# Reordering the work within one step of a software-pipelined attention loop, on TensorE, ScalarE and VectorE

## The chip, the cores and the metric

The kernel runs on one NeuronCore of a Trainium2 chip. The metric is the device time of one execution in microseconds (us), and the median of several runs is compared. TensorE is called PE below, VectorE DVE, ScalarE ACT, GpSimd POOL, and SyncE, which issues the DMAs, SP. All arithmetic that matters here is in float32.

## The reference, cut to what matters

The input is a residual stream of 2 sequences of 1024 tokens by 128 features. First comes a Mamba block (a scan over the tokens), then six transformer layers. Only the six layers are touched by the change:

```python
for i in range(6):
    x = attn_layer(shift_tokens(x), Wqkv[i], q_scale[i], k_scale[i], Wo[i]) + x
    x = ffn_layer(shift_tokens(x), ln_g[i], ln_b[i], W1[i], b1[i], W2[i], b2[i]) + x

def attn_layer(x, Wqkv, qs, ksc, Wo):          # 16 heads of 64, windows of 32 tokens
    q, k, v = jnp.split(x @ Wqkv, 3, -1)
    q = l2norm(q) * qs
    k = l2norm(k) * ksc
    q = q * cos * scale + rotate_half(q) * sin * scale
    k = k * cos / scale + rotate_half(k) * sin / scale
    out = local_attention(q, k, v)             # softmax over this window and the one before
    return out @ Wo
```

## The kernel before, in words

The core runs the Mamba block for the first 360 us and then the transformer block, which is one long loop written out in full. Its unit of attention work is a tile: 256 tokens of one pair of heads in one sequence and one layer. There are `NSTEPS = 384` tiles (6 layers x 2 sequences x 8 head pairs x 4 groups of 256 tokens), and the loop has `NSTEPS + PHASE = 416` steps. `PHASE` is 32, the tiles of one layer and one sequence.

Every engine has its own instruction stream, and in each of them the same loop over `n` is written out. A tile takes nine steps to pass through the pipeline, so at step `n` an engine works on several tiles of different age:

- tile n: PE `project` (q and k in one PSUM bank, L994, then v, L1000), ACT `squares` (L1155, of q and k) and `copy_v` (L1174), DVE `norms` (L1256, the sums of the squares)
- tile n-1: DVE `tables` (L1275, L1277, products with the rotary tables, out of the same PSUM bank), and for an even n `clamp_pair` (L1263) for the tiles n-2 and n-1
- tile n-2: POOL `rotate` (L1366, L1367, and L1371, the multiplication with the inverse norms RN)
- for an odd n: ACT `norm_pair` (L1109, L1112) makes RN for the tiles n-3 and n-2
- tile n-4: PE `qk_transposed` (L980), ACT `copy_qk` (L1148)
- tile n-5: PE `scores` (mask L943, products L948), DVE `least` (L1232), ACT `exponents` (L1122)
- tile n-6: PE `p_transposed` (L1011), ACT `copy_p` (L1164)
- tile n-7: PE `values` (L966), DVE `normalise` (L1244, L1247)
- tile n-8: PE `out_transposed` (L930), ACT `copy_out` (L1137)

The order on each engine within a step is the order of the calls in its loop, and a wait on a semaphore holds up everything behind it on that engine. Two waits matter most here. `out_transposed(n)` writes a part of PSUM bank 3, and ahead of it stands `wait(pe, oT, m)` with m = n-8: the `copy_out` of the step before must have read that part. `squares(n)` waits with `act.wait_ge(qk_ps, n + 1)` for the first four matmuls of `project(n)` in the same step.

In 7 of the 32 steps of a phase (from the second phase on) PE has other work behind `p_transposed`: the output projection at u = 6 and 9 (u is n modulo 32), the mean at 7 and 11, the variance at 8 and 12, and the whole feed-forward part at 15. In the phases of the second sequence POOL scales the rotary tables of the next layer in four steps (u = 20 to 23, L1349, L1356).

Of the kernel before, what the change touches and what calls it, by code (L numbers as in the profile page):

```python
# [44 lines left out]
def wait(eng, sem, value):  # L45

    if isinstance(value, int) and value <= 0:
        return
    eng.wait_ge(sem, value)


def load_set(nc, act, k):

    act.add_instruction(mybir.InstLoadActFuncSet(name=nc.get_next_instruction_name(), act_func_set_id=k))  # L54
# [707 lines left out]
def transformer_block(nc, d, keep):  # L762
    with ExitStack() as ctx:  # L763
# [156 lines left out]
        def _(pe):  # L920
            def out_transposed(n):
                m = n - 8
                if not 0 <= m < NSTEPS:
                    return
                wait(pe, pr, min(n - 5, NSTEPS))
                wait(pe, oT, m)
                pe.wait_ge(on, m + 1)
                for k in range(2):
                    src = ON[:, m % 2, :, :].rearrange("p (k h) d -> p k (h d)", k=2)[:, k, :]
                    mm = nc.tensor.transpose(ps[:, 3, (1 + k) * P:(2 + k) * P], src, ident[:])  # L930
                mm.then_inc(oT_ps, 1)

            def scores(n):
                m = n - 5
                if not 0 <= m < NSTEPS:
                    return
                b, l, i, s, par = place(m)
                if m == 0:
                    pe.wait_ge(s_ones, 2)
                wait(pe, pr, m)  # L940
                wait(pe, oT, m - 3)
                for h in range(2):
                    nc.tensor.matmul(ps[:, 3 + h, 0:P], identb[:], MASKB[:, int(s == 0), h, :], start=True, stop=True)  # L943
                pe.wait_ge(qkT, m + 1)
                for slot in range(2):
                    for h, quad in spread_tiles:
                        c0 = PAD + s * STEP + window(slot, quad) * WIN
                        mm = nc.tensor.matmul(ps[32 * quad:32 * quad + 32, 3 + h, slot * DH:(slot + 1) * DH],  # L948
                                              QKT[DH * h:DH * h + DH, 0, c0:c0 + WIN],
                                              QKT[DH * h:DH * h + DH, 1, c0 - WIN:c0 + WIN],  # L950
                                              start=False, stop=True, skip_group_check=True)
                mm.then_inc(s_ps, 1)
# [18 lines left out]
            def qk_transposed(n):  # L971
                m = n - 4
                if not 0 <= m < NSTEPS:
                    return
                wait(pe, qkT, m)
                pe.wait_ge(qk, m + 1)
                for x in range(2):
                    for k in range(2):
                        src = QK[:, m % 2, :, :].rearrange("p (k x h) d -> p k x (h d)", k=2, x=2)[:, k, x, :]
                        mm = nc.tensor.transpose(ps[:, 2, (x * 2 + k) * P:(x * 2 + k + 1) * P], src, ident[:])  # L980
                mm.then_inc(qkT_ps, 1)
# [88 lines left out]

            for n in range(NSTEPS + PHASE):
                u, t = n % PHASE, n // PHASE - 1
                qk_transposed(n)
                out_transposed(n)
                scores(n)
                values(n)
                if u == U_FFN + 1 and t >= 0:
                    pe.wait_ge(x2, 2 * t + 2)
                project(n)
                p_transposed(n)  # L1080
                if t >= 0:
                    for c in range(2):
                        if u == U_WO[c]:
                            out_proj(t, c)
                        if u == U_MEAN[c]:
                            mean(t, c)
                        if u == U_VAR[c]:
                            var(t, c)
                    if u == U_FFN:
                        feed_forward(t, n)  # L1090
# [9 lines left out]
        def _(act):  # L1100
# [3 lines left out]
            def norm_pair(n):  # L1104
                p = (n - 3) // 2
                if n % 2 == 0 or not 0 <= p < NSTEPS // 2:
                    return
                act.wait_ge(ssm, p + 1)
                nc.scalar.activation(SS[:, p % 2, :], SS[:, p % 2, :], ACT.Ln, scale=LN_SCALE).then_inc(lns, 1)  # L1109
                act.wait_ge(lns, p + 1)  # L1110
                wait(act, qk, 2 * p - 2)
                nc.scalar.activation(RN[:, p % 2, :], SS[:, p % 2, :], ACT.Exp, scale=-0.5, bias=lnb[:]).then_inc(rn, 1)  # L1112
# [14 lines left out]
            def copy_out(n):  # L1127
                m = n - 8
                if not 0 <= m < NSTEPS:
                    return  # L1130
                b, l, i, s, par = place(m)
                act.wait_ge(oT_ps, m + 1)
                act.wait_ge(s_ps, min(n - 4, NSTEPS))
                act.wait_ge(mn, min(n - 4, NSTEPS))
                if i == 0 and m >= PHASE:
                    act.wait_ge(wo_ps, 2 * (m // PHASE - 1) + s // 2 + 1)
                nc.scalar.copy(OT[:, s // 2, i, (s % 2) * STEP:(s % 2 + 1) * STEP].rearrange("p (w k c) -> p k w c", w=2, k=2),  # L1137
                               ps[:, 3, P:3 * P].rearrange("p (k w c) -> p k w c", k=2, w=2)).then_inc(oT, 1)

            def copy_qk(n):  # L1140
                m = n - 4
                if not 0 <= m < NSTEPS:
                    return
                b, l, i, s, par = place(m)
                act.wait_ge(qkT_ps, m + 1)
                wait(act, s_ps, m - 2)
                c0 = PAD + s * STEP
                nc.scalar.copy(QKT[:, :, c0:c0 + STEP], ps[:, 2, :].rearrange("p (x c) -> p x c", x=2)).then_inc(qkT, 1)  # L1148

            def squares(n):  # L1150
                if n >= NSTEPS:
                    return
                act.wait_ge(qk_ps, n + 1)
                wait(act, ss, n - 1)
                nc.scalar.activation(SQ[:, n % 2, :, :].rearrange("p a d -> p (a d)"), ps[:, n % 2, :],  # L1155
                                     ACT.Square).then_inc(sq, 1)
# [42 lines left out]

            for n in range(NSTEPS + PHASE):  # L1200
                u, t = n % PHASE, n // PHASE - 1
                norm_pair(n)
                copy_qk(n)
                exponents(n)
                if u == U_FFN and t >= 0:
                    load_set(nc, act, GELU)
                copy_out(n)
                squares(n)
                copy_p(n)
                copy_v(n)  # L1210
                if u == U_FFN and t >= 0:
                    gates(t, n)
                    load_set(nc, act, EXP_LN)
                if t >= 0:
                    for c in range(2):
                        if u == U_MEAN[c] + 1:
                            deviation(t, c)
                        if u == U_VAR[c]:
                            inverse(t, c)
# [5 lines left out]
        def _(dve):  # L1225
# [24 lines left out]
            def norms(n):  # L1250
                if n >= NSTEPS:
                    return
                p, k = n // 2, n % 2
                dve.wait_ge(sq, n + 1)
                wait(dve, rn, p - 1)
                nc.vector.tensor_reduce(SS[:, p % 2, 8 * k:8 * k + 8], SQ[:, n % 2, :, :], AX.X, ALU.add).then_inc(ss, 1)  # L1256

            def clamp_pair(n):
                p = n // 2 - 1
                if n % 2 or not 0 <= p < NSTEPS // 2:  # L1260
                    return
                dve.wait_ge(ss, 2 * p + 2)
                nc.vector.tensor_scalar(SS[:, p % 2, :], SS[:, p % 2, :], 1e-24, None, ALU.max).then_inc(ssm, 1)  # L1263
# [49 lines left out]
            for n in range(NSTEPS + PHASE):  # L1313
                u, t = n % PHASE, n // PHASE - 1
                least(n)
                normalise(n)
                clamp_pair(n)
                tables(n)
                norms(n)
                if t >= 0:  # L1320
                    for c in range(2):
                        if u == U_WO[c]:
                            add_attn(t, c)
                        if u == U_MEAN[c]:
                            centre(t, c)
                    if u == U_FFN:
                        hidden(t, n)
                        add_ffn(t, n)
# [179 lines left out]
```

## Time and profile before

| what | value |
|---|---|
| median of 3 runs | 2195.34 us (2191.26 to 2197.39) |
| the profiled execution's own time | 2195.34 us |
| its span, first to last instruction | 2193.1 us |
| mean granted TensorE clock | 0.973 of full speed |
| PE, DVE, ACT, POOL busy | 2025.4, 1545.8, 1407.1, 1225.7 us |

The time lies 2.2 us above the span; this is start and end, outside the instructions. Busy time is the sum over instructions that lie on an engine, with overlaps counted once. The six layers fill about 1830 us of the span.

### The profile page before, as it was taken

The numbers are of one execution on the slowest core, as the hardware profiler recorded it, in microseconds if no ns is written. First come the engines' busy times: TensorE is split into PE (matmuls) and PEld (weight loads), VectorE is DVE, ScalarE is ACT, GpSimd is POOL, SyncE is SP. The second block draws the span as 40 slices with busy tenths as digits, with TensorE's granted clock in tenths as the row PEclk, the third lists the DMA queues.
The fourth block names the chain that finished last, engine by engine and source line by source line (L and its number), as shares of the span: only waits on it lengthen the run. The fifth ranks groups of instructions, "written<-read, shape, count | busy, mean of one in ns | idle before, by whom it ended". The sixth has DMA issues, their size and how long they took to land. (4 is left out here: it accounts for less than half of the span.)

```text
span 2193.1 us, 84824 instructions
## 1 busy us (share of the span) xinstructions
PE 2025.4 (92%) x32996; PEld 1379.3 (63%) x32996; DVE 1545.8 (70%) x2879; ACT 1407.1 (64%) x4165; POOL 1225.7 (56%) x1376
## 2 busy tenths in 40 slices
PE   7788898999899999999998999998999989999986
PEld 3332335885775876766866758767668667587672
DVE  1598996885775866857857758668678577596673
ACT  5532235876675866756866758667678667586672
POOL 1465874764754754845646546548456465475450
PEclk9888789999999999999999999999999999999998
DMA  1311212111121211221111211112211111121110
GB/s 60 135 67 67 67 39 78 42 42 34 38 80 28 51 36 36 51 70 36 45 34 36 80 30 48 36 33 50 77 36 45 35 35 44 28 51 29 26 30 20
DMA packets 148100, 104.45 MB, mean 48 GB/s; under 512 B 15778, under 2 KB 140256, under 8 KB 146176
## 3 DMA queue, kind: packets, MB, share of 16 engines
q1 hardware_dynamic: 147712, 99.07, 16.2%
q8 instruction: 269, 4.41, 0.9%
q14 instruction: 119, 0.97, 0.2%
HBM read 48.31 MB, written 1.18 MB: 23 GB/s over the span
## 5 line engine op out<-in xcount | busy, mean ns | idle before, releaser
L1371 POOL TENSOR_TENSOR QK<-QK,RN 128x512 f32<-128x512 f32 x384 | 400.2, 1042 | 430.7 <-ACT RN L1112 413.9
L1122 ACT ACTIVATE PR<-ps,MN 128x64 f32<-128x64 f32 x1536 | 357.2, 316 | 166.0 <-DVE MN L1232 150.0
L1366 POOL TENSOR_TENSOR QK<-PC,PS 128x256 f32<-128x256 f32 x384 | 278.8, 726 | 304.7 <-PE ps L980 300.6
L994 PE MATMUL ps<-W,XS 128*128 128x256 f32 x1536 | 436.4, 407 | 5.2 <-PEq L64 4.1
L1148 ACT COPY QKT<-ps 128x512 f32<-128x512 f32 x384 | 224.8, 585 | 285.7 <-PE ps L980 285.4
L994 PEld LDWEIGHTS ps<-W,XS 128*128 128x128 f32 x1536 | 261.6, 190 | 62.5 <-issue 4.9
L1232 DVE TENSOR_REDUCE MN<-ps 128x4 f32<-128x256 f32 x384 | 162.6, 423 | 188.4 <-PE ps L948 186.3
L1256 DVE TENSOR_REDUCE SS<-SQ 128x8 f32<-128x512 f32 x384 | 260.9, 680 | 32.4 <-ACT SQ L1155 31.2
L1275 DVE TENSOR_TENSOR PC<-ps,TC 128x512 f32<-128x512 f32 x384 | 261.7, 682 | 28.2 <-POOL QK L1367 21.9
L1367 POOL TENSOR_TENSOR QK<-PC,PS 128x256 f32<-128x256 f32 x384 | 279.9, 729 | 0.0
L980 PE MATMUL ps<-ident,QK 128*128 128x128 f32 x1536 | 231.7, 273 | 38.0 <-POOL QK L1371 37.9
L1277 DVE TENSOR_TENSOR PS<-ps,TS 128x512 f32<-128x512 f32 x384 | 260.9, 679 | 0.0
L1000 PE MATMUL ps<-W,XS 128*128 128x128 f32 x1536 | 252.1, 287 | 0.0
L1000 PEld LDWEIGHTS ps<-W,XS 128*128 128x128 f32 x1536 | 202.4, 191 | 77.4 <-issue 76.6
L1155 ACT ACTIVATE SQ<-ps 128x512 f32<-128x512 f32 x384 | 244.0, 635 | 4.2 <-PE ps L994 4.2
L980 PEld LDWEIGHTS ps<-ident,QK 128*128 128x128 f32 x1536 | 180.1, 141 | 86.3 <-issue 85.3
L966 PE MATMUL ps<-V,PT 64*32 64x65 f32 x12288 | 200.4, 225 | 1.5 <-ACT PT L1164 0.2
L716 POOL TENSOR_TENSOR scr<-U,scr 128x1024 f32<-128x1024 f32 x64 | 150.6, 2354 | 84.4 <-DVE scr L599 84.2
L484 ACT ACTIVATE ps<-DL,a_neg 128x1024 f32<-128x1024 f32 x64 | 71.6, 1118 | 172.5 <-DVE scr L599 171.2
L948 PE MATMUL ps<-QKT 64*32 64x64 f32 x12288 | 175.3, 222 | 5.9 <-issue 5.9
L1247 DVE TENSOR_TENSOR ON<-ps,RC 128x256 f32<-128x256 f32 x384 | 163.0, 424 | 13.7 <-DVE RC L1244 0.5
L1024 PE MATMUL ps<-OT,WO 128*128 128x512 f32 x384 | 171.1, 599 | 0.9 <-ACT DEV L1184 0.9
(137 smaller groups left out, 3221.0 us busy)
## 6 DMA issues: line engine op xcount, KB each, us to landing
V<-V SPq DMA_DIRECT2D x384, 97.5 KB, 2.2
scr<-B_rows SPq DMA_DIRECT2D x32, 512.0 KB, 3.6
V<-V SPq DMA_DIRECT2D x288, 32.5 KB, 2.0
W<-in_Wqkv SPq DMA_DIRECT2D x40, 192.0 KB, 2.8
TC<-in_tcos SPq DMA_DIRECT2D x6, 1024.0 KB, 5.1
TS<-in_tsin SPq DMA_DIRECT2D x6, 1024.0 KB, 7.5
WO<-in_Wo SPq DMA_DIRECT2D x6, 512.0 KB
W<-in_W SPq DMA_DIRECT2D x6, 341.0 KB, 3.6
```

Of the source, the lines that this page charges most:

```text
L980: mm = nc.tensor.transpose(ps[:, 2, (x * 2 + k) * P:(x * 2 + k + 1) * P], src, ident[:])
L994: mm = nc.tensor.matmul(ps[:, par, k * 2 * P:(k + 1) * 2 * P], cols[k], W[:, i, 0:2, :].rearrange("p t m -> p (t m)"), start=True, stop=True)
L1000: mm = nc.tensor.matmul(ps[:, 5, (2 + k) * P:(3 + k) * P], cols[k], W[:, i, 2, :], start=True, stop=True)
L1122: e = nc.scalar.activation(PR[:, m % 2, h, slot * DH:(slot + 1) * DH], ps[:, 3 + h, slot * DH:(slot + 1) * DH], ACT.Exp, scale=-1.0, bias= ...
L1148: nc.scalar.copy(QKT[:, :, c0:c0 + STEP], ps[:, 2, :].rearrange("p (x c) -> p x c", x=2)).then_inc(qkT, 1)
L1155: nc.scalar.activation(SQ[:, n % 2, :, :].rearrange("p a d -> p (a d)"), ps[:, n % 2, :], ACT.Square).then_inc(sq, 1)
L1256: nc.vector.tensor_reduce(SS[:, p % 2, 8 * k:8 * k + 8], SQ[:, n % 2, :, :], AX.X, ALU.add).then_inc(ss, 1)
L1275: nc.vector.tensor_tensor(PC[:, par, :, :].rearrange("p (k a) d -> p k (a d)", k=2), src, TC[l % 2][:, 2 * s:2 * s + 2, :], ALU.mult)
L1277: nc.vector.tensor_tensor(PS[:, par, :, :].rearrange("p (k a) d -> p k (a d)", k=2), src, TS[l % 2][:, 2 * s:2 * s + 2, :], ALU.mult).then ...
L1366: nc.gpsimd.tensor_tensor(QK[:, par, :, 0:hd], PC[:, par, :, 0:hd], PS[:, par, :, hd:DH], ALU.add)
L1367: nc.gpsimd.tensor_tensor(QK[:, par, :, hd:DH], PC[:, par, :, hd:DH], PS[:, par, :, 0:hd], ALU.add).then_inc(rot, 1)
L1371: nc.gpsimd.tensor_tensor(QK[:, par, :, :], QK[:, par, :, :], bcast_last(RN[:, m // 2 % 2, 8 * par:8 * par + 8], DH), ALU.mult).then_inc(q ...
```

## The change

Three engines get another order of calls within a step; no instruction, shape or buffer is changed, and every wait stays with its instruction. On PE, `out_transposed` goes ahead of `qk_transposed`. On ACT, `copy_qk` goes ahead of `norm_pair`, and `squares` goes ahead of `copy_out`. On DVE, `clamp_pair` goes from behind `normalise` to behind `norms`, the end of the step.

```diff
@@ tensor
             for n in range(NSTEPS + PHASE):
                 u, t = n % PHASE, n // PHASE - 1
+                out_transposed(n)
                 qk_transposed(n)
-                out_transposed(n)
                 scores(n)
                 values(n)
@@ scalar
             for n in range(NSTEPS + PHASE):
                 u, t = n % PHASE, n // PHASE - 1
+                copy_qk(n)
                 norm_pair(n)
-                copy_qk(n)
                 exponents(n)
                 if u == U_FFN and t >= 0:
                     load_set(nc, act, GELU)
+                squares(n)
                 copy_out(n)
-                squares(n)
                 copy_p(n)
                 copy_v(n)
@@ vector
                 least(n)
                 normalise(n)
-                clamp_pair(n)
                 tables(n)
                 norms(n)
+                clamp_pair(n)
```

## Rows read from the trace of the kernel before

**Rows 1.** The page: busy time by engine, and the granted clock in 40 slices.

```profile
PE 2025.4 (92%) x32996; PEld 1379.3 (63%) x32996; DVE 1545.8 (70%) x2879; ACT 1407.1 (64%) x4165; POOL 1225.7 (56%) x1376
PEclk9888789999999999999999999999999999999998
```

**Rows 2.** Stretches: us, busy (count) of PE, PEld, DVE, ACT, POOL, clock, DMA.

```profile
380.84:460.82 79.98, 79.98 (x1971) 68.89 (x1969) 72.00 (x157) 71.07 (x241) 58.21 (x74) 1.00 0.18 42
1184.00:1203.00 19.00, 14.34 (x332) 11.98 (x333) 12.27 (x27) 11.58 (x38) 18.69 (x21) 1.00 0.16 40
```

**Rows 3.** Timeline of one plain step: start, us, engine, line, tiles, count, idle before.

```profile
1166.31 0.60 PE L980 MATMUL ps<-ident,QK 128*128 128x128 f32 x4
...
1166.75 0.38 PE L930 MATMUL ps<-ident,ON 128*128 128x128 f32 x2
...
1166.96 0.28 PE L943 MATMUL ps<-MASKB,identb 128*128 128x128 bf16 x2
...
1167.17 0.45 PE L948 MATMUL ps<-QKT 64*32 64x64 f32 x32
...
1167.75 0.42 DVE L1232 TENSOR_REDUCE MN<-ps 128x4 f32<-128x256 f32 x1 [0.43 <-PE ps L948]
...
1167.96 1.13 PE L994 MATMUL ps<-W,XS 128*128 128x256 f32 x4
...
1168.21 0.93 ACT L1122 ACTIVATE PR<-ps,MN 128x64 f32<-128x64 f32 x4 [0.57 <-DVE MN L1232]
...
1169.02 0.39 ACT L1137 COPY OT<-ps 128x256 f32<-128x256 f32 x1
1169.27 0.64 ACT L1155 ACTIVATE SQ<-ps 128x512 f32<-128x512 f32 x1
...
1169.61 0.60 PE L980 MATMUL ps<-ident,QK 128*128 128x128 f32 x4
1169.81 0.37 ACT L1164 COPY PT<-ps 128x256 f32<-128x256 f32 x1
...
1170.08 0.38 ACT L1174 COPY V<-ps 128x256 f32<-128x256 f32 x1
```

**Rows 4.** Timeline: ACT and POOL at the start of the next, odd step.

```profile
1170.35 0.23 ACT L1109 ACTIVATE SS<-SS 128x16 f32<-128x16 f32 x1
...
1170.61 0.31 ACT L1112 ACTIVATE RN<-SS,lnb 128x16 f32<-128x16 f32 x1
...
1170.82 0.56 ACT L1148 COPY QKT<-ps 128x512 f32<-128x512 f32 x1
...
1171.06 1.04 POOL L1371 TENSOR_TENSOR QK<-QK,RN 128x512 f32<-128x512 f32 x1 [1.66 <-ACT RN L1112]
```

**Rows 5.** Timeline where `squares` waits for `project`, in the first steps.

```profile
370.23 1.03 PE L994 MATMUL ps<-W,XS 128*128 128x256 f32 x4
...
371.30 0.60 ACT L1155 ACTIVATE SQ<-ps 128x512 f32<-128x512 f32 x1 [0.28 <-PE ps L994]
```

**Rows 6.** Timeline where PE waits for ACT, and where it waits for POOL.

```profile
1136.90 1.04 POOL L1371 TENSOR_TENSOR QK<-QK,RN 128x512 f32<-128x512 f32 x1
...
1138.09 0.63 PE L980 MATMUL ps<-ident,QK 128*128 128x128 f32 x4 [0.91 <-POOL QK L1371]
...
1147.47 0.69 ACT L1197 ACTIVATE HID<-ps,VEC 128x512 f32<-128x512 f32 x1 [0.42 <-PE ps L1051]
1148.21 1.13 PE L1060 MATMUL ps<-CEN,W 128*128 128x512 f32 x2
```

**Rows 7.** The waits: who waited for whom, us in total, times, longest us.

```profile
PE ps L980 <- POOL QK L1371: 37.9, 32, 1.5
```

**Rows 8.** Timeline where PE waits for ACT before the variance.

```profile
1105.61 1.13 PE L1036 MATMUL ps<-DEV,ones 128*128 128x512 f32 x2 [1.27 <-ACT DEV L1179]
```

**Rows 9.** Groups by line: busy us, mean ns, idle before; then one line's durations.

```profile
L1263 DVE TENSOR_SCALAR SS<-SS 128x16 f32<-128x16 f32 x192 | 89.2, 465 | 0.1
L1263 DVE TENSOR_SCALAR SS<-SS x192: 164/598/759, 366.7 to 2119.1; 128x16 f32<-128x16 f32 x192
```

## The prediction, made before the changed kernel was run

> **What bounds the kernel now.** I read the page first. PE is busy for 92% of the span and no other engine for more than 70% [rows 1]. A busy PE need not be a full one, so I then asked for a stretch of plain attention steps, and the reader should see that PE is busy for 79.98 of 79.98 us there, at a granted clock of 1.00 [rows 2]. That stretch runs from the first matmul of `qk_transposed` in step 8 to that in step 32, so a plain step takes 79.98 / 24 = 3.33 us, and PE alone sets it. DVE and ACT have about 8 and 9 us to spare in it, a third of a microsecond a step each. The timeline of one step shows what order this hangs on [rows 3]. PE runs back to back from 1166.31 to 1169.61, 3.30 us. ACT takes `copy_qk`, `exponents`, `copy_out`, `squares`, `copy_p`, `copy_v`. The waits show that PE stands for something longer than a fraction in very few places: 32 times, 37.9 us in all, for POOL's multiplication [rows 7]. A change of order can lower only that, and can raise everything else.
>
> **PE: `out_transposed` first.** Nothing is added. The two transposes take 0.21 us of PE (1166.75 to 1166.96) and the four of `qk_transposed` 0.44 (1166.31 to 1166.75) [rows 3]. So the scores start as long after the step's start as before, `copy_qk` can start 0.21 later, and `out_transposed` comes 0.44 earlier. What it waits for is `copy_out` of the step before. That ended at 1169.02 + 0.39 = 1169.41, and PE's next step began at 1169.61: 0.20 us of cover is left where 0.64 was. With this edit alone nothing would be lost.
>
> **ACT: `squares` ahead of `copy_out`.** This is the edit that decides. `squares(n)` waits for the first part of `project(n)`. In the step shown that ends at 1167.96 + 1.13 = 1169.09, and before the change `copy_out` filled the time until then, from 1169.02 [rows 3]. Now `copy_out` stands behind `squares`, and the next step of PE begins with what waits for `copy_out`. That closes a loop from one `out_transposed` to the next. I call its start 0:
> - PE: `out_transposed` 0.21, `qk_transposed` 0.44, mask 0.21 (1166.96 to 1167.17), scores to `project` 0.79 (1167.17 to 1167.96), so `project` starts at 1.65. Its first part ends 1.13 later, at 2.78 [rows 3].
> - ACT starts `squares` 0.04 later: 370.23 + 1.03 = 371.26 against 371.30 where ACT did wait for it [rows 5]. That is 2.82. The exponents don't hold it up: scores at 0.86, `least` 0.58 later, the exponents 0.46 after that, and ACT is free 0.81 later, at 2.71 [rows 3].
> - From the start of `squares` to the next operation of ACT it is 0.54 (1169.27 to 1169.81), so `copy_out` starts at 3.36 and ends 0.39 later, at 3.75 [rows 3].
> - The trace of before has no wait of PE for `copy_out`. The nearest rows give 0.05 us from the end of an ACT operation to PE's matmul (1148.16 to 1148.21) and 0.15 from the end of POOL's to the transposes (1137.94 to 1138.09) [rows 6]. A transpose is the nearer kind of work and ACT the nearer engine, so I take 0.10 and keep both ends.
>
> The loop takes 3.85 us where PE needs 3.33. In each plain step PE stands idle for 0.52 us at its beginning, waiting for ACT, and everything behind it on PE is late by this: transposes, scores, values, projection. No other engine's work makes up for it, since ACT, DVE and POOL wait for this very PE work.
>
> How often? `out_transposed` runs in the steps 8 to 391, and `squares` in the steps to 383, so there are 376 passages from a step n (8 to 383) to the next. In 11 phases, 7 of the 32 steps have PE work behind `p_transposed` that covers the wait (the smallest, a mean, has two matmuls of 512 columns, as the variance has, and those take 1.13 us [rows 8]): 77 drop out. In 31 of the rest PE already stands waiting for POOL's multiplication, by 1.2 us on average (37.9 / 32) [rows 7], and the new wait lies inside that one: one in each of 11 phases and four in each of five phases with table scaling, with the 32nd before step 8. That leaves 376 - 77 - 31 = 268 passages. 268 x 0.52 = 139 us.
>
> Small terms: in 22 of the covered steps PE waits for ACT's square of the deviation, which stands at the end of ACT's step [rows 8]. ACT now comes to its end at 3.36 + 0.25 + 0.27 + 0.27, about 4.15; before it was at 1170.35 - 1166.31 = 4.04 [rows 3, 4]. So 22 x 0.11 = +2 us. Where PE waits for POOL, the out transposes now run inside the wait: 16 separate stretches (11 single ones, 5 chains paced by POOL) x 0.21 = -3 us.
>
> **ACT: `copy_qk` ahead of `norm_pair`.** In an odd step, Ln, Exp and `copy_qk` run from 1170.35 on without a gap, and POOL's L1371 starts 0.45 after Exp did [rows 4]. Now `copy_qk` starts at 0.21 + 0.60 + 0.04 = 0.85 from the step's start, Ln 0.56 later at the latest, at 1.41, Exp at 1.67, and POOL at 2.12 instead of 1171.06 - 1169.61 = 1.45: 0.67 later. It ends at 3.16, and the transposes that need it come at 3.85 + 0.21 in the next step. So it is hidden behind PE's step, with 0.9 us to spare. `exponents` could start 0.21 behind Exp, at 1.88, and `least` holds them to 1.90, so the loop isn't longer in odd steps. If there were no cover, it would be paid at the 16 stretches where POOL is already what PE waits for, 0.67 us each at most: 11 us. There it takes the place of the 0.52 that stands in the count for the passage before, so I add nothing.
>
> **DVE: `clamp_pair` last.** It costs 465 ns on average, but between 164 and 759 [rows 9], in the middle of an even step, between `normalise` and `tables`. DVE's work of a step, 72.00 / 24 = 3.0 us [rows 2], begins with `least` at 1.44, so its end is near 4.4, or 0.6 into PE's next step. There POOL should be idle (it waits for RN until 2.1), and the clamp should take near 0.17. That is up to (465 - 170) x 192 = 57 us less of DVE. It is worth nothing in time: `least` comes at 1.44 of the next step, and DVE is free well before. Ln, which waits for the clamp, comes at 1.41. The Trainium skill (Perfetto Trace Analysis, section Optimizing Scalar/DVE Operations) says that VectorE and GpSimd share a read port, which an operation of VectorE that uses two ports holds for itself. The spread of 164 to 759 agrees with that, and by it the clamp is shorter wherever GpSimd rests.
>
> **The sum.** 139 + 2 - 3 = +138 us. The profiled execution had 2195.34 us, which is also the median of the runs, so the forecast is 2333 us. Its own bounds: with a release of 0.05 and a spacing of 0.52 behind `squares` the loop is 3.78 and the sum 0.45 x 268 - 1 = 120; with 0.15 and half a tenth more, because `squares` and `copy_out` may have to wait for PE's semaphore as well as for the queue, it is 3.95 and the sum 0.62 x 268 - 1 = 165. That is 2315 to 2360 us.
>
> **The rivals.**
> - *The clock falls with PE's idle time.* PE would be busy for 3.3 of 3.85 us. For it: in the Mamba block the slices show 7 to 9 tenths [rows 1]. Against it: in the stretch with table scaling PE is busy for 14.34 of 19.00 us, less than it would be now, at a clock of 1.00 [rows 2]. If one twentieth of the 268 steps ran at half clock, their 3.33 us would double: +45 us, 2375. Chance 0.04. [...]
> - *No change.* ACT finishes `copy_out` in time, because ACT has 9 us to spare in 80 and the change adds no work anywhere. Then the time stays at 2195, within 7 us. Against it stands only the order: `squares` can't start before 2.82. The Trainium skill (Perfetto Trace Analysis, section Identifying the Most-Contended Engine) would have the engine with the highest occupancy set the time; PE's work is unchanged, and by that rule the result is 2195 too. Chance 0.05.
> - *Only POOL is late.* The out wait is hidden after all, and the later RN reaches PE in the 16 stretches where POOL is what PE waits for: up to +11, 2206. It decides if PE's wait for POOL grows while none for `copy_out` appears. Chance 0.04.
> - *Faster.* PE fills its waits for POOL with the out transposes, 32 x 0.21 = 7 us, 2188. This decides from the point where `copy_out` ends before PE's step does, that is if 3.85 is in truth under 3.33. I see no way to 0.5 us less. Chance 0.03.
> - *The wait in each step*, as worked out: 0.84.
>
> **How the numbers follow.** The likeliest is 2333. The range takes its own bounds, 2315 to 2360, and for the count of passages (20 more or fewer are 10 us) something on either side: 2300 to 2370. The cases outside hold under 0.2. A difference under 0.3%, some 6.6 us, can't be told from none. Faster 0.03, same 0.05, slower 0.92.
>
> **What would show it.** In a plain step of the changed kernel: L930 first, with an idle time of about 0.5 us of PE before it put down to L1137, which began about 3.36 after the last L930. L1155 should have idle time before it, released by L994. The step should be 3.85 us. L1263's mean should fall towards 0.2, the waits of PE for POOL should stay near 38 us, and the clock in the layers at 1.00. The forecast is wrong if L1137 ends before PE is through with L1011, or if the wait of PE is for another engine.

## The result, and the profile after

The changed kernel takes 2319.73 us in the median (2310.66 to 2320.74, 4 runs), the kernel before 2196.14 us in the same comparison. The ratio is 1.0557, with a 95% interval of 1.0526 to 1.059: slower by 5.6%, some 122 us. The forecast was 2333 us, with a range of 2300 to 2370. The profiled execution had 2314.46 us, which is 119 us above the one of before.

The page of the changed kernel, busy time by engine and the granted clock, against [rows 1]:

```profile
PE 2074.2 (90%) x32996; PEld 1376.2 (60%) x32996; DVE 1484.2 (64%) x2879; ACT 1449.0 (63%) x4165; POOL 1224.1 (53%) x1376
PEclk9888889999999999999999999999999999999998
```

The clock is what it was. PE's busy time has grown by 49 us with the same instructions; the profile models the ends of matmuls, so a part of a wait is drawn as work. How long PE waited must be read from the starts of its instructions.

The stretch of the changed kernel from the mask of step 8 to that of step 32, with the columns of [rows 2]:

```profile
381.06:473.11 92.05, 84.59 (x1971) 68.58 (x1968) 66.88 (x157) 75.09 (x241) 58.48 (x73) 1.00 0.15 37
```

92.05 / 24 = 3.84 us a step, where it was 3.33, at a clock of 1.00. Over the plain steps of all layers the mean is 3.83 us, where it was 3.35.

The timeline of one plain step of the changed kernel, as in [rows 3]:

```profile
1226.96 0.41 PE L930 MATMUL ps<-ident,ON 128*128 128x128 f32 x2 [0.31 <-issue]
...
1227.20 0.60 PE L980 MATMUL ps<-ident,QK 128*128 128x128 f32 x4
...
1227.64 0.28 PE L943 MATMUL ps<-MASKB,identb 128*128 128x128 bf16 x2
...
1227.85 0.46 PE L948 MATMUL ps<-QKT 64*32 64x64 f32 x32
...
1228.45 0.42 DVE L1232 TENSOR_REDUCE MN<-ps 128x4 f32<-128x256 f32 x1 [1.06 <-PE ps L948]
1228.63 1.13 PE L994 MATMUL ps<-W,XS 128*128 128x256 f32 x4
...
1228.90 0.93 ACT L1122 ACTIVATE PR<-ps,MN 128x64 f32<-128x64 f32 x4 [0.48 <-DVE MN L1232]
...
1229.80 0.60 ACT L1155 ACTIVATE SQ<-ps 128x512 f32<-128x512 f32 x1
...
1230.09 0.38 PE L1011 MATMUL ps<-ident,PR 128*128 128x128 f32 x2
1230.30 0.37 ACT L1137 COPY OT<-ps 128x256 f32<-128x256 f32 x1
...
1230.76 0.41 PE L930 MATMUL ps<-ident,ON 128*128 128x128 f32 x2 [0.29 <-issue]
```

The reader can walk round the loop: out transposes at 1226.96, `project` at 1228.63, its first part to 1229.76, `squares` at 1229.80, `copy_out` from 1230.30 to 1230.67, and the next out transposes at 1230.76, 3.80 us after the last.

Two links of it need a second look. `squares` has no idle time before it, because the exponents are drawn to 1229.83. But in the step of [rows 3] the next operation of ACT began 0.81 us after the exponents did, and here it begins 0.90 after (1228.90 to 1229.80), which is 0.04 after the first part of `project`, the same release as in [rows 5]. So ACT waited for PE, by 0.09 us. And on PE `p_transposed` (L1011) is drawn to 1230.47. In the kernel before, the next work began 0.22 us after it (the `qk_transposed` of 1169.61):

```profile
1169.39 0.38 PE L1011 MATMUL ps<-ident,PR 128*128 128x128 f32 x2
```

So PE could have gone on at 1230.31, and it stood until 1230.76, 0.45 us.

The waits of the changed kernel, as in [rows 7]:

```profile
PE ps L930 <- issue: 93.7, 304, 0.7
...
PE ps L980 <- POOL QK L1371: 19.9, 23, 1.0
```

The new wait is put down to "issue" and not to ACT's L1137. The name of the releaser has to be found from the timeline, or by an experiment. What PE waits for POOL has nearly halved from the 37.9 us of [rows 7].

Where the 120 us lie, worked out from the start of the mask (L943) of each of the 384 tiles in the two timelines: the step lengths after less those before.

| passages | number | sum |
|---|---|---|
| plain | 246 | +117.5 us (0.478 each) |
| the first behind each feed-forward part | 11 | +4.5 |
| u = 13 and 14, where PE waited for POOL | 22 | +2.8 |
| u = 22 to 25 with table scaling | 20 | -0.3 |
| u = 6 | 11 | -7.2 |
| all others | 73 | +2.6 |

### The profile page after: what moved, and what is told of

It is laid out like the page before. It is cut to its first block and busy times, and to the rows that moved or that the text cites. A ratio compares the mean times of both kernels' runs of the same rounds, so it can differ in the third digit from the quotient of the medians.

```text
span 2312.2 us, 84824 instructions
## 1 busy us (share of the span) xinstructions
PE 2074.2 (90%) x32996; PEld 1376.2 (60%) x32996; DVE 1484.2 (64%) x2879; ACT 1449.0 (63%) x4165; POOL 1224.1 (53%) x1376
## 3 DMA queue, kind: packets, MB, share of 16 engines
q8 instruction: 269, 4.41, 0.8%
## 5 line engine op out<-in xcount | busy, mean ns | idle before, releaser
L1275 DVE TENSOR_TENSOR PC<-ps,TC 128x512 f32<-128x512 f32 x384 | 261.5, 681 | 38.1 <-POOL QK L1367 37.9
L980 PE MATMUL ps<-ident,QK 128*128 128x128 f32 x1536 | 231.8, 273 | 20.3 <-POOL QK L1371 19.9
L930 PE MATMUL ps<-ident,ON 128*128 128x128 f32 x768 | 155.5, 284 | 93.7 <-issue 93.7
L1155 ACT ACTIVATE SQ<-ps 128x512 f32<-128x512 f32 x384 | 230.5, 600 | 3.4 <-PE ps L994 2.9
L930 PEld LDWEIGHTS ps<-ident,ON 128*128 128x128 f32 x768 | 83.6, 140 | 198.7 <-issue 186.5
```

The source lines that it names most:

```text
L1275: nc.vector.tensor_tensor(PC[:, par, :, :].rearrange("p (k a) d -> p k (a d)", k=2), src, TC[l % 2][:, 2 * s:2 * s + 2, :], ALU.mult)
```

## The experiments

**1. The two edits that make the loop, alone.**

```diff
@@ tensor
-                qk_transposed(n)
                 out_transposed(n)
+                qk_transposed(n)
@@ scalar
-                copy_out(n)
                 squares(n)
+                copy_out(n)
```

> Only two of the four edits: out_transposed first on PE, and squares ahead of copy_out on ACT. The loop theory (copy_out is late for an out_transposed that now begins PE's step) expects the whole loss here: 2310 to 2325 us, with plain steps of 3.80 us. The rival, that RN comes later to POOL because norm_pair stands behind copy_qk, expects about 2196, as norm_pair is where it was.

Measured: 2308.67 us, just below what was expected, ratio 1.0505 (1.0471 to 1.0538). Nine tenths of the loss come from these two. `norm_pair` is where it was, so the rival falls. By the masks, the steps lose what they lose in the changed kernel, except that the passages of u = 14 and 22 are some 7 us shorter in sum: what the later RN costs, with the later clamp's part in it.

**2. Only ACT's half of it.**

```diff
-                copy_out(n)
                 squares(n)
+                copy_out(n)
```

> Only squares ahead of copy_out; PE keeps its order. The loop theory: from the out transposes, now 0.44 into PE's step, it is 0.21 + 0.21 + 0.79 to project, then 1.13 + 0.04 + 0.50 + 0.37 + 0.09 as in the changed kernel, 3.34 us against PE's own 3.33. So it just touches: 2194 to 2206 us. If the late copy_out costs by itself (ACT as a whole too late), 2250 or more.

Measured: 2214.6 us, ratio 1.0077 (1.0055 to 1.01). That is outside what I expected, by 9 us. The stretch from step 8 to step 32 tells most of it:

```profile
381.22:462.11 80.89, 80.89 (x1970) 68.79 (x1968) 72.25 (x157) 72.41 (x241) 58.16 (x74) 1.00 0.18 42
```

80.89 / 24 = 3.37 us a step: the loop of 3.34 touches PE's 3.33 and adds 0.04 a step, some 11 us over the 246 plain passages. Another 7.1 us of the profiled execution are in u = 6, and experiment 5 says what that is.

**3. Only PE's half.**

```diff
-                qk_transposed(n)
                 out_transposed(n)
+                qk_transposed(n)
```

> Only out_transposed first on PE. The loop theory: copy_out ends 0.20 us before PE's step does, less 0.09 for the release, so nothing is lost and the waits for POOL may be filled by up to 7 us: 2187 to 2198 us. If an out_transposed at the front of the step costs whatever ACT does, 2250 or more.

Measured: 2193.67 us, ratio 0.9985 (0.9969 to 1.0001). So neither half costs much, 17 us (7 of them in u = 6) and nothing that is clear of noise, and both together 111. The cost is in the cover: PE's edit takes 0.44 of the 0.64 us, ACT's the rest and more.

**4. The whole change, with the wait taken away.** The out transposes go to PSUM bank 3 for even tiles and to bank 4 for odd ones, whose columns are free, so that they need only the `copy_out` of two steps back.

```diff
-                wait(pe, oT, m)
+                wait(pe, oT, m - 1)
                 pe.wait_ge(on, m + 1)
...
-                    mm = nc.tensor.transpose(ps[:, 3, (1 + k) * P:(2 + k) * P], src, ident[:])
+                    mm = nc.tensor.transpose(ps[:, 3 + m % 2, (1 + k) * P:(2 + k) * P], src, ident[:])
...
-                               ps[:, 3, P:3 * P].rearrange("p (k w c) -> p k w c", k=2, w=2)).then_inc(oT, 1)
+                               ps[:, 3 + m % 2, P:3 * P].rearrange("p (k w c) -> p k w c", k=2, w=2)).then_inc(oT, 1)
```

> The whole change, but the out transposes of even and odd tiles go to different PSUM banks (3 and 4), so out_transposed waits for the copy_out two steps back. The scores still wait for the last copy_out, 0.65 into the step. The loop theory expects the loss to be gone: 2185 to 2200 us, plain steps of 3.33 us, with squares still ahead of copy_out and RN still late. Any theory in which the order of ACT's or DVE's work costs by itself expects 2300 or more.

Measured: 2207.65 us, ratio 1.0048 (1.0031 to 1.0065). That is 8 us above what was expected, but all four edits are in it, and all but 10 to 11 of the 122 us are gone. The same stretch of this kernel:

```profile
387.07:466.55 79.48, 79.48 (x1971) 69.11 (x1969) 66.66 (x157) 73.36 (x241) 58.32 (x73) 1.00 0.18 43
```

79.48 / 24 = 3.31 us a step, and the plain passages of all layers lose -0.6 us in sum against before. This shows that the releaser behind "issue" was `copy_out`. The 10 us that are left were not expected. Of the 11.3 us by the masks, 5.5 are in u = 6, and the rest mostly in u = 13 and 22, where PE waits for POOL.

**5. The stalls at u = 6.** In the trace of before, the scores of step u = 6 stop halfway in three of the four phases in which a next layer's tables are loaded. The timeline of the first:

```profile
626.07 1.63 SPq L843 DMA_DIRECT2D TC<-in_tcos  x1
...
627.75 0.42 SPq L844 DMA_DIRECT2D TS<-in_tsin  x1
...
634.90 0.44 PE L948 MATMUL ps<-QKT 64*32 64x64 f32 x28
...
637.26 0.30 PE L948 MATMUL ps<-QKT 64*32 64x64 f32 x4 [1.92 <-issue]
```

28 of the 32 matmuls run, and the last four come 2 us later. Eight us before, SP issued 2 MB of tables. The load of the DMA engines from 620 to 640 us, in 40 slices:

```profile
DMA  6001034030016200933998998989791054200001
```

They are nine tenths busy from about 630 to 636, and the stall falls into the end of this. No semaphore stands between two matmuls of one `scores`, so it isn't a wait for data that the code names. What else could be held up was not clear to me before the run, and my expectation took it for the V shift.

```diff
-                    if u == 2 and b == 0 and 1 <= l < DEPTH - 1:
+                    if u == 8 and b == 0 and 1 <= l < DEPTH - 1:
```

> The kernel before, with one thing moved: SP loads the rotary tables of the next layer (2 MB, four times) at step u = 8 of a phase instead of u = 2. In the profiles of before the scores or values of u = 6 stand still 2 to 4 us in some of these phases, for the V shift that goes through the same DMA engines. If those tables are the cause, the stalls go and the time is 2183 to 2191 us; if they aren't, it stays at 2193 to 2198 us.

Measured: 2190.54 us, ratio 0.997 (0.9959 to 0.9982), and the step u = 6 is 8.1 us shorter in sum over the phases, with 0.1 us of change in the sum of all other steps. In before, this step is 12.42, 12.55 and 13.99 us long in three phases, where it is 10.17 in the others. In this kernel it is 10.16 to 10.39 in all of them. So the table loads caused the stalls, by whatever way. How many there are differs from profile to profile: in experiments 2 and 4 all four phases with table loads have them, in the kernel before three, in the changed kernel one (11.04 us) and in experiment 1 none. The last two have the longer steps, which leave the DMAs half a microsecond more each; that this is the reason isn't shown. The two fewer in the changed kernel, and the shorter one that is left, are the -7.2 in the table above.

**6. Only the later `norm_pair`.**

```diff
-                norm_pair(n)
                 copy_qk(n)
+                norm_pair(n)
```

> Only copy_qk ahead of norm_pair. RN comes 0.5 to 0.7 us later. Theory: it is hidden in plain steps and costs only where PE already waits for POOL, in 16 stretches: plus 5 to 11 us, 2200 to 2207 us. The rival (no cover even there, or cover everywhere): 2195 us if hidden everywhere, 2250 or more if it reaches PE in each odd step.

Measured: 2201.15 us, ratio 1.0024 (1.0012 to 1.0036), +5 us. The waits of PE for POOL, against [rows 7]:

```profile
PE ps L980 <- POOL QK L1371: 46.7, 44, 1.9
```

9 us more than before, in the masks at u = 13 (+5.2) and 22 (+2.7); the plain passages lose nothing. So the later RN is paid exactly where POOL is behind already.

**7. Only the later clamp.**

```diff
-                clamp_pair(n)
                 tables(n)
                 norms(n)
+                clamp_pair(n)
```

> Only clamp_pair at the end of DVE's step. DVE's busy time falls by some 55 us, because the clamp no longer meets POOL's work, and the time stays: 2190 to 2198 us. If DVE's time counted for anything, 2140 to 2180.

Measured: 2203.49 us, ratio 1.0025 (1.0012 to 1.0038), +6 us, which is above what was expected. DVE's time for the clamp fell to 40.3 us, 210 ns each, from 89.2 [rows 9], its whole busy time by 29 us to 1516.5 and not by 55, and the kernel is slower all the same. ACT shows why:

```profile
L1109 ACT ACTIVATE SS<-SS 128x16 f32<-128x16 f32 x192 | 41.1, 214 | 78.2 <-DVE SS L1263 78.2
```

The clamp now stands behind `norms`, and in this kernel `norm_pair` is still the first thing that ACT does in the next, odd step. So ACT waits there for 78.2 us in all, where it waited for nothing before and waits 0.6 us in the changed kernel, in which `copy_qk` goes first. By the masks, +3.1 us are in u = 15 and +2.2 in u = 22. In u = 15 of one phase Ln starts 1.6 us later than before, the exponents 0.29 later and the load of the GELU table, for which the feed-forward part waits, 0.29 later; DVE's `tables` start where they did. In u = 22 POOL waits for RN, RN for the clamp.

**8. The order of ACT put back in the changed kernel.**

```diff
-                squares(n)
                 copy_out(n)
+                squares(n)
```

> The whole change with only the order of squares and copy_out put back. The loop theory: plain steps of 3.33 us again, copy_out done 0.2 us before PE's step ends, and the late RN costs 5 to 11 us at POOL's stretches against up to 7 us of waits filled: 2190 to 2206 us. If the order on PE or DVE were a cause by itself, above 2230.

Measured: 2204.61 us, ratio 1.0034 (1.0021 to 1.0046). One edit of the four undone brings back 115 of the 122 us, and what is left is of the size of what experiments 6 and 7 cost.

**9. What the experiments point to.** First the two that came out faster, one of them only within noise, together.

> The two changes that were each a little faster than before, together: out_transposed first on PE (ratio 0.9985 alone) and the table loads at u = 8 (0.997 alone). They act in different places, so the sum: 2184 to 2190 us. If the gain of the first was noise, 2190.

Measured: 2183.66 us, ratio 0.9946 (0.9926 to 0.9965).

Then the table loads at u = 8 with POOL's scaling spread over eight even steps:

```diff
-U_WO, U_MEAN, U_VAR, U_FFN, U_TAB = (6, 9), (7, 11), (8, 12), 15, 20
+U_WO, U_MEAN, U_VAR, U_FFN, U_TAB = (6, 9), (7, 11), (8, 12), 15, 16
...
-                for tab in (TC, TS):
-                    piece = tab[l % 2][:, 2 * j:2 * j + 2, :]
+                for tab in ((TC, TS)[j % 2],):
+                    piece = tab[l % 2][:, j // 2 * 2:j // 2 * 2 + 2, :]
...
-                if b == 1 and l + 1 < DEPTH and U_TAB <= u < U_TAB + 4:
+                if b == 1 and l + 1 < DEPTH and u >= U_TAB and u % 2 == 0:
                     if u == U_TAB:
                         scale_rows(l + 1)
-                    scale_tables(l + 1, u - U_TAB)
+                    scale_tables(l + 1, (u - U_TAB) // 2)
```

> Table loads at u = 8, and POOL scales one table piece in each even step from u = 16 to 30 instead of two pieces in each of the steps 20 to 23. PE's 20 waits for POOL in these stretches come to some 28 us of the 37.9, with steps of 4.95 us. Spread out, POOL has 2.5 + 0.64 us of work a step against PE's 3.33, so they should go: 2158 to 2168 us. If POOL's work is late for another reason, 2185 or more.

Measured: 2159.29 us, ratio 0.9832 (0.981 to 0.9855).

And all three:

> All three: out_transposed first on PE, table loads at u = 8, scaling spread over eight even steps. 2155 to 2166 us. This should be the fastest; the first of the three should be worth less than before, as fewer waits for POOL are left to fill.

Measured: 2155.32 us, ratio 0.9817 (0.9792 to 0.9841), faster than before by 1.8%. The interval overlaps with that of the kernel before it in this list, so what the order on PE adds isn't shown. The waits of PE for POOL in the profile of this kernel:

```profile
PE ps L980 <- POOL QK L1371: 7.1, 13, 0.7
```

31 of the 38 us of [rows 7] are gone, and with them goes the time.

## Why the prediction was right, and where its terms were off

**The loop** is what costs, as forecast: out transposes, projection, squares, copy. Experiments 1, 4 and 8 show it from three sides. Its length was put at 3.85 us and is 3.80 in the step shown, 3.83 on average. The release of PE by `copy_out` was taken as 0.10 and is 0.09 (1230.67 to 1230.76). The spacing from `squares` to `copy_out` was taken as 0.54 from a row in which `squares` took 0.64; where it waits for `project` it takes 0.60, and the spacing is 0.50. `copy_out` takes 0.37 there and not 0.39. On the other side, the step of before was taken as 3.33 us from the first phase and is 3.35 on average. So a plain passage costs 0.478 us and not 0.52: over 268 passages 11 us too much.

**The number of passages** was right for the plain steps, and by luck for those where PE waits for POOL. There the forecast was 11 x 0.52 at u = 13 less 3 us for out transposes that fill the waits, +2 to +3 us in all. Measured are 2.8 at u = 13 and 14 and -0.3 in the stretches with table scaling, +2.5. But two errors cancel in it. In experiment 1, where RN isn't late, the same passages sum to -4.9 us (+0.6 and -5.5). And PE's waits for POOL, which were to stay near 38 us, fell to 14.1 there and to 19.9 in the changed kernel. So POOL was not late by a fixed 1.2 us behind which the new wait could hide. That it catches up during longer steps would fit; no run was made for this alone.

**The small terms.** The +2 us for ACT's later end before the variance came to 0.3. And the prediction has no term for the DMA: it took the kernel before as free of other stalls, on the strength of the waits between engines, and missed 7 us of the profiled execution, the stalls at u = 6 that the changed kernel doesn't show.

**`norm_pair` later** was put at nothing, since it takes the place of what was counted already. Alone it costs 5 us, and within the change 7 to 8 us by the masks (experiment 1 against the changed kernel, the late clamp's part included), within the bound of 11 that was named. This step missed. In the changed kernel the late RN takes back what the longer steps had gained at POOL's stretches (+2.5 against -4.9 us), and the two errors together are near nothing.

**`clamp_pair` last** was forecast to shorten the clamp to near 0.17 us and to be worth nothing. It is 209 ns in the changed kernel on average, with a median of 165. Alone it makes the kernel 6 us slower, but there Ln stands first in ACT's step; the forecast had Ln at 1.41, behind `copy_qk`, and in the changed kernel ACT waits for the clamp only once, for 0.6 us. No run takes the clamp alone out of the changed kernel, so that it costs nothing there is likely and not shown. The clamp's length hangs on POOL, as was said. In the trace of before, 126 of the 192 clamps begin when a POOL instruction has more than 0.11 us to go, and 118 of them end 0.03 to 0.04 us after it does, as here:

```profile
1345.55 0.72 POOL L1367 TENSOR_TENSOR QK<-PC,PS 128x256 f32<-128x256 f32 x1
1345.66 0.65 DVE L1263 TENSOR_SCALAR SS<-SS 128x16 f32<-128x16 f32 x1
```

In experiment 1 the clamp kept its place, only 22 clamps begin so, and its mean fell to 179 ns. By the Trainium skill (Perfetto Trace Analysis, section Optimizing Scalar/DVE Operations) GpSimd and VectorE share a read port, and the trace agrees.

**The rivals.** The clock stayed at 1.00 in plain steps. "No change", from the engine with the highest occupancy, fell by 5.6%: PE is the busiest before and after, and its work is the same; the order on PE and ACT decides. "Only POOL" and "faster" are at most small parts of the truth: +5 us in experiment 6, and some 3 us of gain in experiment 3, which its interval doesn't divide from none.

**What stays open.** Experiments 6 and 7 cost 11 us together and 8 within experiment 8. The stalls at u = 6 differ between the profiles by up to 14 us (+7.1 in experiment 2, -7.2 in the changed kernel), so single profiles can't divide such small sums. And the way from the table loads to PE's stall isn't shown. The profile page lists a DMA queue of kind "instruction", q8, with 4.41 MB in 269 packets, and a stall between two matmuls without a wait would fit instructions that come late. The packets in the trace of before agree: from the second phase on, in the eight phases without a stall one of them begins 2.3 to 5.1 us before the mask of step u = 6, and in the three with a stall it begins within 0.2 us of the mask, some 9 us after the last one (634.76 us in the first of them, 1.1 us long, while PE stands from 635.34 to 637.26). Which engine a packet is for isn't in the trace, and no run was made to tell.

## What to carry to other kernels

In a pipeline written out by hand, cost a swap of two operations by the cover it leaves: find who waits for each of them in the next step, and how long before that wait it was done. Two swaps, each nearly harmless alone, can use up the same cover from both ends, here 0.64 us, and close a loop from PE over ACT and back to PE that is longer than the bound engine's own step. Then every step pays the difference. And ask of each move not only the plain step, but the few steps in which another engine is already behind, and what stands first on the engine that waits for it: the late clamp made ACT wait 78 us where Ln was first in its queue, and 0.6 us where a copy was.

## What the runs showed of the hardware that was not expected

With 2 MB of table loads in flight, single steps of PE were 2 to 4 us longer, 1.9 us of it in the stall shown between two matmuls that have no wait between them, and moving the loads by six steps removed this. An operation of DVE on 128x16 elements took 0.16 us by itself and up to 0.76 while POOL was busy. A matmul's modelled end hides a part of a wait: steps longer by 0.48 us show 0.3 us of idle time on PE. And the same `squares` takes 0.64 us when it is issued right behind `copy_out` and 0.60 when it had waited for PE.
